# Subtracting the maxima of both score tiles on VectorE in the pairs that hold output products

### Which function is being tuned?

```python
q = rms_norm((latents @ Wq) by heads, q_norm_w)
k = rms_norm((concatenate(context, latents) @ Wk) by heads, k_norm_w)
v = (concatenate(context, latents) @ Wv) by heads
scores = einsum('bhgqd,bhkd->bhgqk', qg, k) * scale
probs = softmax(scores, axis=-1)
out = einsum('bhgqk,bhkd->bhgqd', probs, v)
x = x + out @ Wo
```

### What was edited?

A new function, `by_products`, says for which tiles the subtraction is made by a TensorE product: the first tile of every pair, except in pairs 9, 11, 13 and 15 of units 1 to 15. In those four pairs the spread product is left out, the last score product closes the group, and VectorE adds `minus_max_rows` to both banks of the pair: in one instruction over two banks where they lie side by side, in two where the pair lies in banks 4 and 0.

```diff
@@ -1085,6 +1086,10 @@
 
         if u >= 0:
             eng.wait_ge(s_slot, SLOTS[(u + 1, *OUT_AT[-1])][0] + 1)
+
+    def by_products(u, s, t):
+
+        return t == 0 and (u == 0 or (s, 2) not in OUT_AT)
 
     def adds(u, s):
         return (STEPS - 1) * u + s
@@ -1178,12 +1183,12 @@
                 at = slice((2 * s + t) * P, (2 * s + t + 1) * P)
                 for i, (k, q) in enumerate(PASSES):
                     mm = eng.matmul(ps[:, bank, :], (keysT_hi[u // 2 % 2], keysT_lo)[k][:, at], queries[:, u % 3, q, :],
-                                    start=(i == 0), stop=(t == 1 and i == 2))
-                if t == 0:
+                                    start=(i == 0), stop=(not by_products(u, s, t) and i == 2))
+                if by_products(u, s, t):
                     if s == 0:
                         eng.wait_ge(s_spike, u + 1)
                     shared.spread_maxima(eng, u, bank, False)
-                else:
+                if t == 1:
                     mm.then_inc(s_s, 1)
 
             def weigh_values(n, t):
@@ -1318,14 +1323,18 @@
 
             def less_maxima(u, s):
                 n = STEPS * u + s
-                bank = (2 * n + 1) % 5
                 eng.wait_ge(s_s, n + 1)
                 if s == 0:
                     if u == 0:
                         eng.wait_ge(shared.s_fmax, MAX_SLOTS + 1)
                     else:
                         eng.wait_ge(s_used, SLOTS[(u - 1, *SHIFT_AT)][0] + 1)
-                eng.tensor_tensor(ps[:, bank, :], ps[:, bank, :], shared.minus_rows[:, :], ALU.add).then_inc(s_less, 1)
+                second = (2 * n + 1) % 5
+                banks = [slice(second, second + 1)] if by_products(u, s, 0) else [b for b, tiles in pair_parts(n)]
+                for at in banks:
+                    rows = shared.minus_rows[:, :].unsqueeze(1).broadcast_to([P, at.stop - at.start, BANK])
+                    ins = eng.tensor_tensor(ps[:, at, :], ps[:, at, :], rows, ALU.add)
+                ins.then_inc(s_less, 1)
 
             def low_probs(n):
                 eng.wait_ge(s_hi, n + 1)
```

### What did one profiled run look like?

The page is one execution under the profiler, slowest core; times in us unless marked ns, Lnnn a source line. Parts: engine busy times, 40 slices in busy tenths (PEclk is TensorE's granted clock), DMA queues, the critical chain, the costliest instruction groups (busy, mean ns, idle before and its releaser), DMA issues. The chain is left out here.

```text
span 2168.4 us, 25910 instructions
## 1 busy us (share of the span) xinstructions
PE 2115.0 (98%) x9766; PEld 1716.4 (79%) x9766; DVE 1390.9 (64%) x1838; ACT 1167.1 (54%) x1504; POOL 844.2 (39%) x427
## 2 busy tenths in 40 slices
PE   8999999999999999999999999999999999997789
PEld 6888888888888888788888888888888888876467
DVE  5343434575232322398988889898888988855754
ACT  3222222363111111287887778877878787882742
POOL 1111111110000000077776776776777777781000
PEclk9999999999999999999999999999999999998899
DMA  5444444587454454421314022230412313202232
GB/s 173 138 126 135 129 133 132 182 298 262 146 179 134 145 169 139 147 97 66 129 52 172 30 97 98 85 139 30 163 39 88 129 32 141 73 8 78 91 62 97
DMA packets 170360, 258.24 MB, mean 119 GB/s; under 512 B 24048, under 2 KB 130800, under 8 KB 165136
## 3 DMA queue, kind: packets, MB, share of 16 engines
q1 hardware_dynamic: 170256, 256.84, 34.7%
HBM read 176.08 MB, written 80.74 MB: 118 GB/s over the span
## 5 line engine op out<-in xcount | busy, mean ns | idle before, releaser
L1132 POOL TENSOR_TENSOR probs_sums<-probs_sums,probs_copies 128x1024 f32<-128x1024 f32 x256 | 625.0, 2441 | 664.9 <-ACT probs_copies L1266 656.2
L519 PE MATMUL psum<-wkv_part,key_rowsT_part 128*128 128x512 f32 x3264 | 773.0, 395 | 10.4 <-DVE wkv_part L758 10.4
L519 PEld LDWEIGHTS psum<-wkv_part,key_rowsT_part 128*128 128x128 f32 x3264 | 612.0, 188 | 151.5 <-issue 9.9
L1203 PE MATMUL psum<-probs_part,values 128*128 128x512 f32 x1632 | 447.1, 395 | 0.7 <-DVE probs_part L1333 0.7
L189 DVE TENSOR_REDUCE maxima<-psum 128x1 f32<-128x512 f32 (+1 forms) x544 | 367.3, 685 | 91.5 <-PE psum L181 91.4
L1253 ACT ACTIVATE psum<-psum 128x1024 f32<-128x1024 f32 x326 | 278.1, 868 | 186.7 <-DVE psum L1328 186.5
L1203 PEld LDWEIGHTS psum<-probs_part,values 128*128 128x128 f32 x1632 | 304.2, 188 | 69.9 <-issue 7.2
L1180 PE MATMUL psum<-queries,keysT_hi 128*128 128x512 f32 x1088 | 337.7, 392 | 4.3 <-PEq L368 3.2
L1333 DVE TENSOR_TENSOR probs_part<-psum,probs_part 128x1024 fp32r<-128x1024 f32 x326 | 333.9, 1038 | 4.0 <-ACT probs_part L1273 3.4
L1273 ACT ACTIVATE probs_part<-psum 128x1024 fp32r<-128x1024 f32 x326 | 281.6, 885 | 0.0
L1266 ACT ACTIVATE probs_copies<-psum 128x1024 f32<-128x1024 f32 (+1 forms) x307 | 266.2, 884 | 8.2
(11 more groups left out here) (166 smaller groups left out, 1875.4 us busy)
## 6 DMA issues: line engine op xcount, KB each, us to landing
k_scratch<-q_part SPq DMA_DIRECT2D x68, 512.0 KB, 4.6
key_rows<-in_ctxT SPq DMA_DIRECT2D x64, 512.0 KB, 5.5
keysT_hi<-k_scratch SPq DMA_DIRECT2D x8, 2176.0 KB, 11.2
v_scratch<-w_raw SPq DMA_DIRECT2D x17, 1024.0 KB, 5.1
v_scratch<-v_out SPq DMA_DIRECT2D x17, 1024.0 KB, 5.1
values<-v_scratch SPq DMA_DIRECT2D x8, 2048.0 KB, 9.5
wo_raw<-in_Wo SPq DMA_DIRECT2D x16, 1024.0 KB, 8.8
values<-v_scratch SPq DMA_DIRECT2D x7, 2304.0 KB, 8.2
```

What stands on the lines that cost most here:

```text
L519: mm = eng.matmul(ps[:, bank + half, :], rowsT[s][:, par, k, :], w_part[m][:, k, half * BANK:(half + 1) * BANK], start=(k == 0 and n == 0) ...
L1132: eng.tensor_tensor(sums[:, u % 2, :, :], sums[:, u % 2, :, :], copies[:, adds(u, s) % 2, :, :], ALU.add).then_inc(s_add, 1)
L1203: mm = eng.matmul(ps[:, O_BANK, :], values[:, 2 * s + t, v, :], probs[p][:, n % 3, t, :], start=(s == 0 and t == 0 and i == 0), stop=(s == ...
```

### How long did it take before?

| what | value |
|---|---|
| median of three runs | 2169.37 us (2169.06 to 2170.99) |
| profiled execution | 2170.32 us, span 2168.4 us |
| TensorE busy over the span | 2115.0 us (98%), 9766 products |
| VectorE, ScalarE, GpSimd busy over the span | 1390.9, 1167.1, 844.2 us |
| TensorE busy, 1400 to 1600 us | 200.00 us, 891 products, granted clock 1.00 |
| VectorE, ScalarE, GpSimd busy, 1400 to 1600 us | 177.91, 159.76, 144.90 us |
| spread products, whole kernel (line 202) | 288, of 391 ns mean |

### Faster or slower?

New time over old: 0.9979, so close to no change.

The changed kernel takes 2165.97 us (median of 13 runs, 2163.46 to 2168.35) against 2170.95 us of the kernel before (13 runs): ratio 0.9979, 95% interval 0.9971 to 0.9986. It is 0.2% faster: 5.0 us by the medians, less than half of the 12.9 us that were forecast, and the time lies above the range. The profiled execution has a span of 2164.0 us, 4.4 us less than before.

What follows compares the result with a forecast made beforehand. TensorE was taken as the limit from 965 to 1900 us; 56 dropped products of 0.23 us give 12.9 us, so 2169.4 - 12.9 = 2156.5 us, range 2154.5 to 2161.5 us.

Steps and rivals of the forecast that it cites:

- the 12.9 us that were forecast: Gain expected on TensorE from the dropped products outside the last unit: 56 x 0.23 us.
- A dropped product is worth its place of 0.23 us: On TensorE, a 512-column product follows the one ahead by 0.23 us, so dropping 60 takes off 13.8 us.
- TensorE is full in the whole stage: From 965 to 1900 us TensorE is the limit, shown by 200.00 of 200.00 us busy from 1400 to 1600 us.
- VectorE absorbs its added work: In the four pairs the subtraction grows 0.52 us, within VectorE's 1.08 us wait; some 0.3 us of wait stay.
- The last unit gives nothing: In the last unit ScalarE runs without a gap, so four of the 60 dropped products give no gain.
- the time that the sum started from: The kernel's time before the change as the forecast took it, 2169.4 us.

### Why the gain was less than half of the forecast

**The main cause.** Of the 60 dropped products, 28 stand right before a wait that took their place (pairs 9 and 11 of units 1 to 14). In pairs 9 and 11 of a unit the product that follows the scores is a maximum product, and the pair before (8 or 10) holds three maximum products. The two banks for these products are used in turn, so the first maximum product of pair 9 or 11 needs the bank of the second one of the pair before, and VectorE frees that only after the subtraction of that pair and the low-part work that stands between in its order. This chain starts from the pair before, where the change alters nothing: 2.48 us from the subtraction's start to the weight load of the maximum product before, 2.47 us after. Dropping 0.23 us of TensorE work made TensorE come to the wait 0.23 us earlier: its waits for these reductions rose from 9.5 to 15.9 us, that is by 28 x 0.23 us, and the length of pairs 9 and 11 stayed at 4.85 us.

**That this is the cause, and not VectorE's load**, two runs show. With the third maximum products moved from pairs 6, 8 and 10 to pairs 3, 5 and 7, the changed kernel took 2159.03 us instead of 2165.97 us, and pairs 9 and 11 fell to 4.53 us with all of VectorE's added work in them; the same move in the kernel before left its time unchanged (ratio 0.9997, interval 0.9987 to 1.0006). With the spread products dropped and nothing added on VectorE, the kernel still took 2165.89 us and pairs 9 and 11 still 4.85 us.

**Step by step.**

- A dropped product is worth its place of 0.23 us: right where TensorE is bound by its own products. Pairs 13 and 15 of units 1 to 14 fell by 0.23 us each, 28 x 0.23 = 6.4 us, and with the change in these pairs alone the kernel took 2164.76 us.
- TensorE is full in the whole stage, so every dropped product outside the last unit counts: the step that failed. It rested on 200.00 us busy in 200 us. Of these 56 products 28 counted; the other 28, in pairs 9 and 11, gave nothing. The trace of before listed, under the engine's weight loads, 42 waits of 9.5 us for VectorE's reductions: three in each of 14 units, two of which lie in the very pairs of the change. Matmul records overlap (one lasts 0.39 us, and the next starts 0.23 us after it), so a wait of about 0.2 us of the engine leaves no gap in its busy time. The Trainium skill warns of that measure on its page "Perfetto Trace Analysis", section "Identifying the Most-Contended Engine": the busy share of matmuls is not a good measure of how close a kernel is to its limit, because they are pipelined, and the share of the weight loads is among what is to be used instead. The trace agrees: in 1400 to 1600 us matmul busy fell by 0.1% (200.00 to 199.73 us) while products fell by 0.9% (891 to 883) and weight-load busy by 1.0% (163.60 to 162.02 us). Where the waits lay, neither share told; the list of the waits did.
- VectorE absorbs its added work: right in units 1 to 14. The subtraction over two banks takes 1.23 us, +0.53 us as forecast, and VectorE waits 0.54 us behind pair 9.
- The last unit gives nothing: wrong by a sign. ScalarE had hardly a gap in the second half of that unit, so exponentials that start later cost time: after the change it waits for the longer subtraction in three of the four pairs, and the unit's first 16 pairs take 52.04 us instead of 51.48. With the last unit as before they take 51.40 us, and without the added work 51.34 us.

The pairs explain 6.4 - 0.6 = 5.8 us of gain; the ratio's interval stands for 3.0 to 6.3 us of the 2170.95 us. The measured time lies 9.5 us above the forecast of 2156.5 us: 6.4 us are the products that gave nothing, 0.6 us the last unit, and 1.6 us the time that the sum started from, 2169.4 us, which 13 runs put at 2170.95 us. That leaves 0.9 us. With the third maximum products moved, so that all 56 products count, the gain was 11.8 us by the medians (2170.78 to 2159.03 us; the ratio's interval stands for 8.0 to 15.2 us), near the 12.9 us that were forecast: the price of a product was right, and the places where it counts were wrong. The part behind the cross attention varies between the six profiles by 3.2 us; why, was not tried.

### What carries over to other kernels?

Before pricing a product taken off a full engine, look at what stands right behind it: if that is a wait for a buffer that another engine frees by a chain starting earlier, the saved time becomes wait. Read a full TensorE by products per stretch and by the waits of its weight loads, and count in which stages of the loop these waits fall. When one piece of work stands in several places of a loop, each place is to be priced by itself; here two of four gave all of it, and the other two counted as well once the maximum products that made them wait had been moved.

### What did the runs show of the hardware?

A wait of TensorE for a bank is recorded ahead of the weight load, not the matmul: 0.44 us before the load at 1327.41 us, while the matmul rows around it show no idle time. A longer wait shows at both, and shorter at the matmul; in the last unit, after the change:

```profile
1927.53 0.30 PEld L1185 LDWEIGHTS psum<-queries,keysT_hi 128*128 128x128 f32 x2 [0.81 <-DVE probs_part L1342]
1927.53 0.72 PE L1185 MATMUL psum<-queries,keysT_hi 128*128 128x512 f32 x2 [0.38 <-DVE probs_part L1342]
```

Adding rows over two banks of PSUM in one instruction cost less than two instructions over one bank each: 1.23 us against 2 x 0.70 us.
